# A pre-norm attention and expert-mixture block on one core: the first loads dealt out over two DMA queues, and the first norm's statistics and roots placed ahead of the small steps on decays and mix

## The chip, the cores and the metric

The kernel runs as one launch on one core of a Trainium2 chip. The metric is the time of one execution on the device in microseconds. Engines are named as the profile names them: PE is TensorE (PEld its weight loads), DVE VectorE, ACT ScalarE, POOL GpSimd, SP the engine that issues most DMAs; SPq and ACTq are the issuing of DMAs by SP and ACT.

## What is computed

For x of 2048 rows by 128 values: a layer norm without gain, an attention with 16 heads of 8 values whose scores are multiplied by a mask of decays, a residual; then a second norm and eight experts of 128 to 512 to 128 values, gated by the router's top share of 0.8, and a residual. The attention is the part in question:

```python
m = jnp.mean(x, -1, keepdims=True); v = jnp.var(x, -1, keepdims=True)
xn = (x - m) / jnp.sqrt(v + 1e-5)
q, k, v = proj(Wq, bq), proj(Wk, bk), proj(Wv, bv)        # 16 heads of 8
s = einsum('bhqd,bhkd->bhqk', q, k) / sqrt(8)
dp = clip(decay_params, 0.01, 0.9999)                     # (16, 2)
mix = softmax(mix_weights, -1)                            # (16, 2)
mask = einsum('hnqk,hn->hqk', dp[:, :, None, None] ** abs(t[:, None] - t[None, :]), mix)
x = x + einsum('bhqk,bhkd->bhqd', softmax(s * mask), v).reshape(B, S, 128) @ Wo.T + bo
```

## The kernel before

Each engine has its own program, and the programs meet at semaphores. The 2048 rows stand in 4 quarters of 512 (NB = 4, QB = 512) and 16 tiles of 128 (BT = 4 in a quarter). The decay of a score is built into the operands: for each head the queries and keys are multiplied by exp(log decay x distance from a reference point), in 4 widths plus one plain variant (V = 5, LV = 4). They are made as five 128x512 blocks (`part`), split in a high and a low half, and copied by DMA from `parts` into `stageQ` and `stageK` with other partitions.

**The start.** SP issues the loads of x in four quarters (L371), then the weights, biases and tie table that are wanted late (L374 to L377, semaphore `in_late`), then four copies of ones into `stageK` (L419). ACT issues `cols`, `dec` and `bqk`, each as two DMAs of 64 partitions (every second one) on L628, `mixw` (L629; these seven count on `in_t`), `usum` with the projection weights (L630, `in_w`), and `ident`, `dist`, `absd` (L632, `in_c`). DVE waits for all seven of `in_t` (L1106), clamps the decays (L1107), takes the maximum of the mix weights and subtracts it (L1108, L1110), and only then computes the statistics of each quarter of x (L1088, L1091). It reorders the projection weights (L1115), takes two steps of the softmax of the mix (L1118, L1119), normalises the four quarters (L1095, L1099) and does the other small steps (L1123 to L1132), after which it raises `tables`. ACT takes the logarithm of the decays (L640), the exponential of the mix (L642), the four roots (L645), the four factors of head 0 (L636), and copies the transposed quarters out of PSUM (L653). Each change of function table on ACT is an ACT_TABLE_LOAD.

**From there to the loop.** PE transposes the normalised tiles (L789), multiplies the four quarters by the weights of head 0 (L797), multiplies x by the weights of the values (L808), then the product of head 1 (L797), and fills its time with products whose result nobody reads (L902). ACT adds bias and scale (L664, L670), DVE multiplies the factors in (L1138), ACT and DVE split high and low (L682, L685, L1143; one low part is POOL's, L504). When the five parts of head 0 are made, SP issues 40 copies for head 0 (L357 to L364 queries, L344 and L346 keys), then those of head 1, with the rows of the maxima (L386, L388) in between.

**The loop.** 256 steps, 16 per head: PE makes raw scores eight steps ahead (L826), DVE takes their maxima (L1154, L1161, L1166), PE makes shifted scores (L861, L872), ACT the exponentials (L742), PE the products with the values (L894). After the loop come the output product, the second norm and the experts (L1002 to L1004).

Of the kernel before, what the change touches and what calls it, by code (L numbers as in the profile page):

```python
# [8 lines left out]
ACT = mybir.ActivationFunctionType  # L9
# [8 lines left out]
P = 128  # L18
# [5 lines left out]
NB = S // QB  # L24
BT = QB // P
# [6 lines left out]
LV = len(WIDTHS)  # L32
# [112 lines left out]
def build_program(nc, a, out):  # L145
    ctx = ExitStack()
    with ctx:
# [3 lines left out]
        def sem(name):  # L151
            return ctx.enter_context(nc.semaphore(name))
# [3 lines left out]
        ident = sb("ident", [P, P])  # L156
# [71 lines left out]

        in_x = [sem(f"in_x{i}") for i in range(NB)]
        in_t = sem("in_t")  # L230
        in_c = sem("in_c")
        in_late = sem("in_late")
        in_w, ones_in = sem("in_w"), sem("ones_in")
        first_k = [sem(f"first_k{i}") for i in range(NB)]
# [95 lines left out]

        block = ctx.enter_context(nc.Block())

        def store(sp, i):
            for h in range(2):
                sp.wait_ge(y_done, 2 * i + h + 1)
                c = QB * i + 256 * h
                sp.dma_start(out[c:c + 256, :].rearrange("(t p) e -> p t e", p=P),
                             x1[:, BT * i + 2 * h:BT * i + 2 * h + 2, :]).then_inc(stored, 16)
# [30 lines left out]
        def _(sp):  # L369
            for i in range(NB):  # L370
                sp.dma_start(x[:, BT * i:BT * (i + 1), :],  # L371
                             a["x"][QB * i:QB * (i + 1), :].rearrange("(t p) e -> p t e", p=P)).then_inc(in_x[i], 16)
            for dst, name in ((wv, "wv"), (bvo, "bvo"), (wo, "wo"), (groups, "c_groups")):
                sp.dma_start(dst[:], a[name]).then_inc(in_late, 16)  # L374
            for dst, name in ((wrv, "wr"), (brv, "br"), (b1v, "b1"), (tiev, "c_tie")):
# [246 lines left out]

        @block.scalar
        def _(act):
            for dst, name in ((cols, "c_cols"), (dec, "dec"), (bqk, "bqk")):

                for side in range(2):
                    act.dma_start(dst[side:P - 1 + side:2], a[name].rearrange("(b s r) c -> s b r c", b=NB, s=2)[side])                        .then_inc(in_t, 16)  # L628
            act.dma_start(mixw[:], a["mix"]).then_inc(in_t, 16)  # L629
            act.dma_start(usum[:], a["wqk"].rearrange("p h c -> p (h c)")).then_inc(in_w, 16)  # L630
            for dst, name in ((ident, "c_ident"), (dist, "c_dist"), (absd, "c_absd")):
                act.dma_start(dst[:], a[name]).then_inc(in_c, 16)  # L632
            def factor(k, v):
                if k >= 3 and v == 0:
                    wait_gathered(act, k - 2)
                act.activation(part(k, 1, v), dist[:, QB * v:QB * (v + 1)], ACT.Exp, scale=dec[:, k:k + 1])\  # L636
                    .then_inc(fac_ready, 1)

            act.wait_ge(small, 2)
            act.activation(dec[:], dec[:], ACT.Ln).then_inc(small_act, 1)  # L640
            act.wait_ge(small, 4)
            act.activation(mixw[:], mixw[:], ACT.Exp).then_inc(small_act, 1)  # L642
            for g in range(NB):
                act.wait_ge(bn_done, 2 * BT * (g + 1))
                act.activation(rstd[:, BT * g:BT * (g + 1)], mv[:, BT * g:BT * (g + 1), 1], ACT.Sqrt,  # L645
                               bias=cols[:, 4:5]).then_inc(sqrt_done, 1)
            act.wait_ge(in_c, 16 * 3)
            act.wait_ge(small_act, 1)
            for v in range(LV):
                factor(0, v)  # L650
            for g in range(NB):
                act.wait_ge(transposed, g + 1)
                act.activation(xT[:, QB * g:QB * (g + 1)], quarter[g], ACT.Copy).then_inc(xT_ready, 1)  # L653
            act.wait_ge(tables, 1)

            def projections(k):
# [125 lines left out]

        @block.tensor
        def _(pe):
            pe.wait_ge(in_c, 16 * 3)
            for g in range(NB):
                pe.wait_ge(normed, BT * (g + 1))
                for t in range(BT):
# [296 lines left out]
        def _(dve):  # L1085
            def statistics(src, g, done):
                for t in range(BT * g, BT * (g + 1)):
                    dve.bn_stats(stats[:, t, :], src[:, t, :]).then_inc(done, 1)  # L1088
                dve.wait_ge(done, BT * (2 * g + 1))
                for t in range(BT * g, BT * (g + 1)):  # L1090
                    dve.bn_aggr(mv[:, t, :], stats[:, t, :]).then_inc(done, 1)  # L1091
# [11 lines left out]
                ins.then_inc(small, 1)  # L1103
                dve.wait_ge(small, n)

            dve.wait_ge(in_t, 16 * 7)  # L1106
            next_small(1, dve.tensor_scalar(dec[:], dec[:], 0.01, 0.9999, ALU.max, ALU.min))  # L1107
            next_small(2, dve.tensor_tensor(mixs[:, 0, :], mixw[:, :, 0], mixw[:, :, 1], ALU.max))  # L1108
            for n in range(N):
                next_small(3 + n, dve.tensor_tensor(mixw[:, :, n], mixw[:, :, n], mixs[:, 0, :], ALU.subtract))  # L1110
            for g in range(NB):
                dve.wait_ge(in_x[g], 16)
                statistics(x, g, bn_done)
            dve.wait_ge(in_w, 16)
            dve.tensor_copy(wqk[:].rearrange("p h (r s) -> p h s r", s=2),  # L1115
                            usum[:].rearrange("p (h s r) -> p h s r", h=H, s=2)).then_inc(wqk_ready, 1)
            dve.wait_ge(small_act, 2)
            next_small(5, dve.tensor_tensor(mixs[:, 0, :], mixw[:, :, 0], mixw[:, :, 1], ALU.add))  # L1118
            next_small(6, dve.reciprocal(mixs[:, 1, :], mixs[:, 0, :]))  # L1119
            for g in range(NB):  # L1120
                normalise(xn[:, BT * g:BT * (g + 1), :], x, g, sqrt_done, rstd_ready, normed)
            for n in range(N):
                next_small(7 + n, dve.tensor_tensor(mixt[:, :, 1 + n], mixw[:, :, n], mixs[:, 1, :], ALU.mult))  # L1123
            next_small(9, dve.tensor_scalar(mixs[:, 2, :], mixt[:, :, 1], cols[:, 5:6], cols[:, 1:2],
# [326 lines left out]
```

## Time and profile before

| | us |
|---|---|
| runs | 1000.65, 1004.31, 1004.52 (median 1004.31) |
| the profiled execution | 1002.84 |
| its span in the trace | 1001.0 |

| engine | busy us | share of the span | instructions |
|---|---|---|---|
| PE | 952.6 | 95% | 6660 |
| DVE | 827.2 | 83% | 1496 |
| ACT | 833.2 | 83% | 1590 |
| POOL | 411.3 | 41% | 568 |

The span is the time from the first to the last instruction in the trace; the profiled execution took 1.8 us more than it. Busy shares are averages over stages with different limits, so a stage is read by its own rows.

### The profile page before, as it was taken

Reading aid. Unit: us, or ns where it says so; the run is one execution under the profiler, and the core shown is the slowest. Engines: PE = TensorE matmul, PEld = TensorE weight load, DVE = VectorE, ACT = ScalarE, POOL = GpSimd, SP = SyncE. Lnnn points to the kernel's source line nnn. Section 1 sums busy time; section 2 is a strip of 40 time slices with the busy share of each in tenths; the row PEclk is TensorE's granted clock in tenths of the full one; section 3 lists DMA queues with packets and bytes.
Section 4 is the critical chain, followed back from the end, with each engine's and each line's share of the span. In section 5 each row is a group of like instructions: output and inputs, shape, how many; then the busy total and the mean of one; then the engine's idle time right before and its main releaser. Section 6 shows DMA issues by size and latency. Waiting matters only on the chain.

```text
span 1001.0 us, 19174 instructions
## 1 busy us (share of the span) xinstructions
PE 952.6 (95%) x6660; PEld 527.9 (53%) x6660; DVE 827.2 (83%) x1496; ACT 833.2 (83%) x1590; POOL 411.3 (41%) x568
## 2 busy tenths in 40 slices
PE   2769999999999999999999999999999999999998
PEld 1435454444444454444444444545454378787786
DVE  5768898888888898888888888889798668888875
ACT  4338988989898888989898988888788788898986
POOL 0644444543445444543435454444117304233222
PEclk9858999999999999999999999999999999999999
DMA  3473636262534536352635436354830041405050
GB/s 101 107 151 63 120 65 121 64 119 58 113 81 85 114 62 130 65 104 61 123 68 98 101 66 127 69 112 126 145 128 7 24 66 32 90 17 96 1 96 10
DMA packets 35297, 84.70 MB, mean 85 GB/s; under 512 B 10769, under 2 KB 19857, under 8 KB 28993
## 3 DMA queue, kind: packets, MB, share of 16 engines
q1 hardware_dynamic: 34072, 82.51, 40.6%
q8 instruction: 53, 0.87, 0.4%
q10 hardware_dynamic: 1128, 0.97, 0.3%
q14 instruction: 44, 0.35, 0.1%
HBM read 15.98 MB, written 1.11 MB: 17 GB/s over the span
## 4 chain that ended last, share of the span: by engine, by line
PE 82%; DVE 6%; ACT 6%; issue 3%; DMA 2%; SPq 1%; POOL 0%; ACTq 0%; DVEq 0%; POOLq 0%
PE PV L894 26%; PE B L861 21%; PE A L826 13%; PE B L872 3%; ACT probs L742 3%; PE A L1002 2%; PE B L1002 2%; PE A L1004 2%; PE B L1004 2%; PE A L1003 2%; PE B L1003 2%; PE B L797 2%; PE B L971 1%; PE B L954 1%; ACT hH_t L764 1%
## 5 line engine op out<-in xcount | busy, mean ns | idle before, releaser
L742 ACT ACTIVATE probs<-B 128x512 f32<-128x512 f32 x1024 | 533.2, 600 | 65.6 <-PE B L861 64.8
L1154 DVE TENSOR_REDUCE mx<-A 128x1 f32<-128x1024 f32 x256 | 313.5, 1224 | 107.8 <-PE A L826 106.2
L861 PE MATMUL B<-stageQ,stageK 50*128 50x512 f32 (+2 forms) x1280 | 371.1, 397 | 9.7 <-issue 7.0
L826 PE MATMUL A<-stageK,stageQ 48*128 48x512 f32 (+2 forms) x1536 | 316.6, 383 | 5.6 <-DVE mx L1166 2.8
L861 PEld LDWEIGHTS B<-stageQ,stageK 50*128 50x128 f32 x1280 | 189.5, 191 | 181.5 <-ACT probs L742 110.8
L1161 DVE TENSOR_REDUCE mx<-A 128x1 f32<-128x896 f32 x256 | 276.5, 1080 | 0.0
L894 PE MATMUL PV<-probs,vh 128*32 128x512 f32 x2048 | 275.2, 610 | 0.0
L826 PEld LDWEIGHTS A<-stageK,stageQ 48*128 48x128 f32 x1536 | 190.7, 193 | 29.7 <-DVE mx L1166 5.8
L529 POOL CAST nmp<-nm 128x4 fp32r<-128x4 f32 x64 | 11.9, 186 | 388.9 <-DVE nm L1173 388.9
L872 PE MATMUL B<-ident,dm 64*128 64x64 f32 x512 | 121.5, 237 | 6.0 <-ACT parts L664 4.2
L504 POOL TENSOR_TENSOR parts<-parts 128x512 fp32r<-128x512 f32 x76 | 95.7, 1285 | 25.1 <-ACT parts L685 25.1
L764 ACT ACTIVATE hH_t<-A,b1v 128x512 fp32r<-128x512 f32 x128 | 88.2, 689 | 21.0 <-PE B L1004 11.9
L872 PEld LDWEIGHTS B<-ident,dm 64*128 64x128 f32 x512 | 70.5, 138 | 53.4 <-ACT nmT L725 26.7
L767 ACT ACTIVATE up_t<-A,b1v 128x512 f32<-128x512 f32 x128 | 87.5, 684 | 0.0
L619 POOL TENSOR_TENSOR yacc<-yacc,ytmp 128x512 f32<-128x512 f32 x26 | 44.9, 1727 | 92.1 <-DVE ytmp L1296 92.1
L495 POOL TENSOR_TENSOR parts<-parts,base 128x512 f32<-128x512 f32 x60 | 74.9, 1278 | 7.7 <-ACT parts L636 7.1
L894 PEld LDWEIGHTS PV<-probs,vh 128*32 128x32 f32 x2048 | 40.4, 108 | 60.8 <-issue 34.3
L1166 DVE CUSTOM_DVE_ANT_0 dm<-A,masks 128x128 f32<-128x128 f32 x256 | 71.7, 280 | 0.0
L1330 DVE TENSOR_TENSOR hL_b<-up_t,hH_t 128x512 fp32r<-128x512 f32 x64 | 55.1, 865 | 13.9 <-ACT up_t L767 13.3
L533 POOL TENSOR_TENSOR dm<-dm,nm 128x512 f32<-128x512 f32 x64 | 66.5, 1039 | 0.0
L1330 DVE TENSOR_TENSOR hL_a<-up_t,hH_t 128x512 fp32r<-128x512 f32 x64 | 44.7, 699 | 18.0 <-ACT up_t L767 17.9
L1002 PE MATMUL B<-hH_t,w2h 128*128 128x512 f32 x128 | 50.3, 393 | 0.1
(159 smaller groups left out, 964.5 us busy)
## 6 DMA issues: line engine op xcount, KB each, us to landing
stageK<-parts SPq DMA_DIRECT2D x60, 320.0 KB, 5.4
stageQ<-parts SPq DMA_DIRECT2D x64, 256.0 KB, 3.5
stageK<-parts SPq DMA_DIRECT2D x60, 160.0 KB, 5.7
stageQ<-parts SPq DMA_DIRECT2D x64, 128.0 KB, 3.5
stageQ<-parts SPq DMA_DIRECT2D x64, 64.0 KB, 3.1
stageQ<-nmT SPq DMA_DIRECT2D x256, 4.0 KB
parts<-in_w SPq DMA_DIRECT2D x2, 2048.0 KB, 9.4
gates_a<-scratch SPq DMA_DIRECT2D x2, 1536.0 KB, 15.2
```

The source lines that it names most:

```text
L504: pool.tensor_tensor(part(k, 1, v).bitcast(F32R), part(k, 1, v), part(k, 0, v), ALU.subtract)\
L742: act.activation(probs[:, (BT * t + c) % PROBS, :], B[e % BRING][:, :], ACT.Exp)\
L764: act.activation(hH[g % 4], bank, ACT.Relu, bias=b1v[:, e, c:c + 1])
L767: act.activation(up[g % 4], bank, ACT.Relu, bias=b1v[:, e, c:c + 1]).then_inc(up_out, 1)
L826: return pe.matmul(out_, query_rows(k, i, v, DOT, P * r, P), key_rows(k, j, v, DOT, c0, cn), start=True, stop=True, skip_group_check=True)
L861: return pe.matmul(out_, key_rows(k, j, v, SHIFTED, P * r, P), query_rows(k, i, v, SHIFTED, c0, cn), start=True, stop=True, skip_group_che ...
L872: return pe.transpose(B[(SCORES[t] + 2) % BRING][:, P * r + HALF * h:P * r + HALF * (h + 1)], dm[rows, (t // BT) % 3, r, :], ident[rows, r ...
L894: mm = pe.matmul(PV[32 * c:32 * (c + 1), :], vh[:, k % 2, tiles[c], :], probs[:, (BT * t + c) % PROBS, :], start=(r == 0), stop=(r == BT - 1),
L1002: pe.matmul(bank, w_high, m_high, start=start, stop=False, skip_group_check=True)
L1154: dve.tensor_reduce(mx[:, n % 2, r, 0:1], A[0][:, :], AX.X, ALU.max).then_inc(a_free, 1)
L1161: dve.tensor_reduce(mx[:, n % 2, r, 1:2], A[1][:, 0:896], AX.X, ALU.max).then_inc(a_free, 1)
L1330: dve.tensor_tensor(hL[g % 4], up[g % 4], hH[g % 4].bitcast(F32), ALU.subtract).then_inc(h_ready, 1)
```

## The change

The edits all lie in the first part of each engine's program:

- SP's queue gets, behind the four quarters of x, the loads of `dec` and `bqk` (two DMAs each), `mixw`, `dist` and `absd`, all ahead of the late ones. ACT's queue keeps `ident`, now first and with a semaphore of its own (`in_id`), the two DMAs of `cols` (with `in_cols`) and the projection weights.
- DVE does the statistics of all quarters first, each when its quarter of x has landed; then it waits for `dec`, `bqk` and `mixw` and does the four small steps; then it normalises; the reordering of the weights and the next two small steps come behind the norm.
- ACT waits for `cols` and takes the four roots first, then the logarithm and the exponential; the factor of head 0 for width g comes behind the copy of quarter g.
- PE waits for `ident` alone before its transposes.

```diff
+        def in_turn(eng, dst, name, landed):
+            for side in range(2):
+                eng.dma_start(dst[side:P - 1 + side:2], a[name].rearrange("(b s r) c -> s b r c", b=NB, s=2)[side])\
+                    .then_inc(landed, 16)
...
@@ SP
             for i in range(NB):
                 sp.dma_start(x[:, BT * i:BT * (i + 1), :], ...).then_inc(in_x[i], 16)
+            in_turn(sp, dec, "dec", in_t)
+            in_turn(sp, bqk, "bqk", in_t)
+            sp.dma_start(mixw[:], a["mix"]).then_inc(in_t, 16)
+            for dst, name in ((dist, "c_dist"), (absd, "c_absd")):
+                sp.dma_start(dst[:], a[name]).then_inc(in_c, 16)
             for dst, name in ((wv, "wv"), (bvo, "bvo"), (wo, "wo"), (groups, "c_groups")):
@@ ACT
-            for dst, name in ((cols, "c_cols"), (dec, "dec"), (bqk, "bqk")):
-                for side in range(2):
-                    act.dma_start(...).then_inc(in_t, 16)
-            act.dma_start(mixw[:], a["mix"]).then_inc(in_t, 16)
+            act.dma_start(ident[:], a["c_ident"]).then_inc(in_id, 16)
+            in_turn(act, cols, "c_cols", in_cols)
             act.dma_start(usum[:], a["wqk"].rearrange("p h c -> p (h c)")).then_inc(in_w, 16)
-            for dst, name in ((ident, "c_ident"), (dist, "c_dist"), (absd, "c_absd")):
-                act.dma_start(dst[:], a[name]).then_inc(in_c, 16)
...
+            act.wait_ge(in_cols, 16 * 2)
+            for g in range(NB):
+                act.wait_ge(bn_done, 2 * BT * (g + 1))
+                act.activation(rstd[...], mv[...], ACT.Sqrt, bias=cols[:, 4:5]).then_inc(sqrt_done, 1)
             act.wait_ge(small, 2)
             act.activation(dec[:], dec[:], ACT.Ln).then_inc(small_act, 1)
             act.wait_ge(small, 4)
             act.activation(mixw[:], mixw[:], ACT.Exp).then_inc(small_act, 1)
-            for g in range(NB):
-                act.wait_ge(bn_done, 2 * BT * (g + 1))
-                act.activation(rstd[...], mv[...], ACT.Sqrt, bias=cols[:, 4:5]).then_inc(sqrt_done, 1)
-            act.wait_ge(in_c, 16 * 3)
+            act.wait_ge(in_c, 16 * 2)
             act.wait_ge(small_act, 1)
-            for v in range(LV):
-                factor(0, v)
             for g in range(NB):
                 act.wait_ge(transposed, g + 1)
                 act.activation(xT[:, QB * g:QB * (g + 1)], quarter[g], ACT.Copy).then_inc(xT_ready, 1)
+                factor(0, g)
@@ PE
-            pe.wait_ge(in_c, 16 * 3)
+            pe.wait_ge(in_id, 16)
@@ DVE
-            dve.wait_ge(in_t, 16 * 7)
+            for g in range(NB):
+                dve.wait_ge(in_x[g], 16)
+                statistics(x, g, bn_done)
+            dve.wait_ge(in_t, 16 * 5)
             next_small(1, ...)   # to next_small(4, ...), as before
             for g in range(NB):
-                dve.wait_ge(in_x[g], 16)
-                statistics(x, g, bn_done)
+                normalise(xn[...], x, g, sqrt_done, rstd_ready, normed)
             dve.wait_ge(in_w, 16)
             dve.tensor_copy(wqk, usum).then_inc(wqk_ready, 1)
+            dve.wait_ge(in_cols, 16 * 2)
             dve.wait_ge(small_act, 2)
             next_small(5, ...)
             next_small(6, ...)
-            for g in range(NB):
-                normalise(xn[...], x, g, sqrt_done, rstd_ready, normed)
```

## Rows read from the trace of the kernel before

**Rows 1.** The page: shares of the chain that ended last, by engine.

```profile
PE 82%; DVE 6%; ACT 6%; issue 3%; DMA 2%; SPq 1%; POOL 0%; ACTq 0%; DVEq 0%; POOLq 0%
```

**Rows 2.** The chain of work, 0 to 60 us: start us, us, what.

```profile
4.76 4.22 DMA mixw<-in_mix
...
9.86 0.89 DVE stats L1088 x4
...
15.59 1.12 DVE oT L1099 x4
...
20.47 1.13 PE A L789 x4
21.62 0.61 ACT xT L653
22.27 1.98 PE B L797 x8
```

**Rows 3.** Timeline, 0 to 50 us: start us, us, engine, line, operation, tiles.

```profile
7.20 1.28 ACT L640 ACT_TABLE_LOAD   x1 [7.20 <-issue]
...
9.70 1.28 ACT L642 ACT_TABLE_LOAD   x1
...
11.00 0.23 ACT L642 ACTIVATE mixw<-mixw 128x32 f32<-128x32 f32 x1
...
14.58 0.40 DVE L1115 COPY wqk<-usum 128x512 f32<-128x512 f32 x1
14.69 0.30 ACT L645 ACTIVATE rstd<-mv,cols 128x4 f32<-128x4 f32 x1 [0.87 <-DVE mv L1091]
...
16.30 2.56 ACT L636 ACTIVATE parts<-dist,dec 128x512 f32<-128x512 f16 x4
...
22.36 0.16 DVE L1132 TENSOR_TENSOR sc<-cols 128x1 f32<-128x1 f32 x1
```

**Rows 4.** Line L371, the loads of x: issue ns, first and last start.

```profile
L371 SPq DMA_DIRECT2D parts<-in_x x4: 435/500/507, 0.7 to 2.3; - x4
...
DMA to landing us min/median/max: 3.0/3.9/4.8
```

**Rows 5.** The page's DMA queues, ACT's queue: packets, MB, share.

```profile
q10 hardware_dynamic: 1128, 0.97, 0.3%
```

**Rows 6.** DMA issues, 0 to 45 us: KB, us to landing.

```profile
usum<-in_wqk ACTq DMA_DIRECT2D x1, 256.0 KB, 4.5
```

**Rows 7.** Windows: PE, PEld, DVE, ACT, POOL busy, clock, DMA share, GB/s.

```profile
3.00:4.00 1.00, 0.00 (x0) 0.00 (x0) 0.00 (x0) 0.00 (x0) 0.00 (x0) 1.00 1.08 312
...
80.00:82.00 2.00, 2.00 (x21) 1.17 (x17) 1.45 (x2) 1.79 (x4) 0.00 (x0) 0.78 1.25 229
...
67.30:80.80 13.50, 13.16 (x65) 7.69 (x67) 7.54 (x13) 7.86 (x16) 3.12 (x5) 0.50 0.91 172
```

**Rows 8.** Waits of SP's queue, 0 to 60 us: total us, times, longest.

```profile
SPq L357 <- DVE parts L1143: 20.0, 1, 20.0
```

**Rows 9.** Timeline of SP's queue, 0 to 50 and 68 to 92 us.

```profile
7.51 4.47 SPq L419 DMA_DIRECT2D stageK<-zb  x4
...
77.36 0.61 SPq L388 DMA_DIRECT2D stageQ<-nmT  x1
```

**Rows 10.** The chain of work, 60 to 100 us: start us, us, what.

```profile
60.41 7.01 issue
...
73.12 1.93 PE PV L894 x8
...
77.42 1.93 PE PV L894 x8
...
82.41 0.43 PE B L861
...
89.62 0.99 PE PV L894 x8
...
92.28 0.99 PE PV L894 x8
```

More of the change, by code:

```diff
@@ L230, in build_program @@
         in_t = sem("in_t")
-        in_c = sem("in_c")
+        in_c, in_id, in_cols = sem("in_c"), sem("in_id"), sem("in_cols")
         in_late = sem("in_late")
@@ L624, in _ @@
         def _(act):
-            for dst, name in ((cols, "c_cols"), (dec, "dec"), (bqk, "bqk")):
-                for side in range(2):
-                    act.dma_start(dst[side:P - 1 + side:2], a[name].rearrange("(b s r) c -> s b r c", b=NB, s=2)[side])                        .then_inc(in_t, 16)
-            act.dma_start(mixw[:], a["mix"]).then_inc(in_t, 16)
+            act.dma_start(ident[:], a["c_ident"]).then_inc(in_id, 16)
+            in_turn(act, cols, "c_cols", in_cols)
             act.dma_start(usum[:], a["wqk"].rearrange("p h c -> p (h c)")).then_inc(in_w, 16)
-            for dst, name in ((ident, "c_ident"), (dist, "c_dist"), (absd, "c_absd")):
-                act.dma_start(dst[:], a[name]).then_inc(in_c, 16)
             def factor(k, v):
@@ L637, in factor @@
                     .then_inc(fac_ready, 1)
+            act.wait_ge(in_cols, 16 * 2)
+            for g in range(NB):
+                act.wait_ge(bn_done, 2 * BT * (g + 1))
+                act.activation(rstd[:, BT * g:BT * (g + 1)], mv[:, BT * g:BT * (g + 1), 1], ACT.Sqrt,
+                               bias=cols[:, 4:5]).then_inc(sqrt_done, 1)
             act.wait_ge(small, 2)
@@ L642, in _ @@
             act.activation(mixw[:], mixw[:], ACT.Exp).then_inc(small_act, 1)
-            for g in range(NB):
-                act.wait_ge(bn_done, 2 * BT * (g + 1))
-                act.activation(rstd[:, BT * g:BT * (g + 1)], mv[:, BT * g:BT * (g + 1), 1], ACT.Sqrt,
-                               bias=cols[:, 4:5]).then_inc(sqrt_done, 1)
-            act.wait_ge(in_c, 16 * 3)
+            act.wait_ge(in_c, 16 * 2)
             act.wait_ge(small_act, 1)
-            for v in range(LV):
-                factor(0, v)
             for g in range(NB):
@@ L1111, in _ @@
             for g in range(NB):
-                dve.wait_ge(in_x[g], 16)
-                statistics(x, g, bn_done)
+                normalise(xn[:, BT * g:BT * (g + 1), :], x, g, sqrt_done, rstd_ready, normed)
             dve.wait_ge(in_w, 16)
@@ L1119, in _ @@
             next_small(6, dve.reciprocal(mixs[:, 1, :], mixs[:, 0, :]))
-            for g in range(NB):
-                normalise(xn[:, BT * g:BT * (g + 1), :], x, g, sqrt_done, rstd_ready, normed)
             for n in range(N):
```

## The prediction

> **What bounds the kernel now.** I read the page first. PE is busy 95% of the span and makes 82% of the chain that ended last [rows 1]. That is the loop and the experts, which the change leaves alone. All edits lie in the first 30 us, so the next view is the chain over the first 60 us: there the chain runs over single DMAs and over DVE [rows 2]. A gain made there is a shift of all that follows, if nothing behind it has a limit of its own.
>
> The chain says how the start is spent. The load of the mix weights, last of seven on the semaphore `in_t`, is issued at 4.76 and lands 4.22 us later, at 8.98. Four small DVE steps follow until 9.86, then the statistics of four quarters until 14.58, where the reordering of the weights begins. The first quarter is normalised from 15.59 (its reciprocal starts 0.2 before), the fourth is transposed from 20.47 and copied from 21.62, and the product of head 0 starts at 22.27 [rows 2, 3]. The statistics take 4.72 us there, though x has been in place for long: its first quarter is issued at 0.7 and lands 3.0 us later, at 3.7, its last is issued at 2.3 and lands after 4.8, at 7.1 [rows 4]. So DVE stands idle for 5 us with x at hand, because it waits for the decays and the mix first.
>
> **The change part by part.**
>
> *Statistics first.* A quarter costs 4.72 / 4 = 1.18 us. With landings from 3.7 to 7.1, four of them end at 3.8 + 4.7 = 8.5 if DVE binds, and at 7.1 + 1.2 = 8.3 if the last landing does. Two things alter the landings. The small loads no longer share the DMA engines with x, but `ident` (64 KB) and the projection weights (256 KB) come next to it, and the engines are full by then (share 1.08, 312 GB/s [rows 7]): 0.32 MB at that rate delay the last quarter by 1.0 us at most. I take 8.7 for the end of the statistics, with 8.5 and 9.3 as bounds.
>
> *The small steps.* `mixw` becomes the ninth issue on SP. SP's issues take 0.50 us [rows 4]; with the four on decays and biases it is issued at about 5.1. Its landing behind 1 MB of x in one queue has no row of before. The nearest are its own 4.2 us behind six small loads [rows 2], 4.5 for the projection weights [rows 6], 4.8 for the last of x, and 3.0 from below [rows 4]. That gives 8.1 to 9.9, and 9.3 by the nearest row, the same load. The loads then bind and not the statistics, by about half a microsecond. The small steps cost 9.86 - 8.98 = 0.88 as before, so the reciprocal that opens the norm starts near 10.3 instead of 15.4: 5.1 us earlier.
>
> Here a page of the Trainium skill speaks against the new dealing out. The row first: ACT's queue has 1128 packets [rows 5], which is eight loads of 128 rows, 1024, and 104 more. The page "DMA: Bandwidth & Descriptors" (section "Why a DMA increments its semaphore by 16 and not by 1") says that a DMA runs on the largest k up to 16 that divides the slowest dimension of both sides, and that each engine used posts its own completion. The views of these loads have 4 outermost, so k is 4 for six of the eleven loads and 16 for five: 24 + 80 makes exactly the 104, and the trace agrees. By the same page (section "Queues, rings and completion order") an engine takes a queue's descriptors in order, so decays and biases would now stand behind x on four engines alone.
>
> *The order on ACT.* Eleven DMA issues ended at 7.20, and a table load ran right behind them [rows 3]; four issues end near 3.1, and the table of the roots is in place long before the first statistics. The last root takes 0.30, to 9.0. Then come, in the path of the copies, a table load of 1.28, the logarithm, as long as the exponential's 0.23, a load of 1.28 and the exponential [rows 3]: 3.0 us, to 12.0. The first quarter is normalised at 10.3 + 0.2 + 1.1 = 11.6 and transposed at 11.6 + 1.13 = 12.7 [rows 2], so ACT is free 0.7 us ahead of it. `dist` and `absd`, behind `mixw` on SP, are issued by 6.6 and wanted at 13.3 by the first factor: 6.7 us, where no load of x took more than 4.8 [rows 4].
>
> *The factors between the copies.* Before, the four factors (2.56 us) were done ahead of the last copies [rows 3]. Now a copy (0.61) and a factor (0.64) alternate, 1.25 us a round and a little for the issue, against quarters that come every (20.47 - 15.59 - 1.12) / 3 = 1.25 [rows 2]. The last copy starts up to 0.1 late. The product of head 0 then starts 22.27 - 15.37 = 6.9 behind the reciprocal, plus that 0.1, at 17.3: 5.0 us earlier. Its operand on the other side, the reordered weights, is made behind the norm, at 15.2 + 0.4 = 15.6, which is covered by 1.7. The tables follow: two small steps and two reads (about 0.6 by the stretch from 14.98 to 15.37) and the rest, which took from 20.42 to 22.52 [rows 3], so 18.4. ACT wants them when the product has ended, at 17.3 + 1.98 = 19.3 [rows 2]. The cover is 0.9 us; what exceeds it would be on the path.
>
> *SP's queue* gains seven issues, some 3.7 us: its copies of ones ended at 11.98 and now end near 15.7 [rows 9]. Before, SP then waited 20.0 us for the parts of head 0, until 31.98 [rows 8]; now it waits until 27.0. With 11 us of cover the issues cost nothing. From there on its copies follow one another, with no other wait in the first 60 us [rows 8], and PE's 7.01 us of idleness until 67.42 [rows 10] ends with the last of them. This stretch begins with the parts of head 0 and keeps its length, so the shift passes through it whole.
>
> *The sum.* 1002.84 - 5.0 = 997.8 against the profiled execution. That execution is 1.5 below the median of the runs shown, 1004.31, from which the same shift gives 999.3. The four times spread over 3.9 us, so I predict between the two, 998.6.
>
> **The rivals.**
>
> *The decays land late.* If `mixw`, in the queue behind x, only starts its 4.2 us when x has landed at 7.1, it lands at 11.3 and DVE stands idle again: 2.0 us of the gain are lost, 3.0 stay. 999.8 by the profiled execution, 1001.3 by the median. For it: nothing before had to follow x in one queue. Against it: the same load waited behind six small ones, on engines busy with x, and took 4.2 all the same [rows 2].
>
> *ACT's tables bind.* If a load held the engine for twice its record, the last root at 9.0 would be followed by 2.56 + 0.23 + 2.56 + 0.23, to 14.6, and by four copies and three factors (4.4) to 19.0; the product starts 3.2 us earlier than before, 1001.1 by the median. Against it: the load of 9.70 ends at 10.98 and its function starts at 11.00 [rows 3]. The Trainium skill ("ScalarE: Activation LUTs", section "What ACT_TABLE_LOAD costs") gives 1.38 us of drain beside the 1.28 of the load; the trace shows the 1.28 and none of the drain.
>
> *The clock.* From 67.4 on PE is the bound, busy 13.16 of 13.5 us at 0.50 of the clock, 1.2 GHz, until it rises to 2.4 near 80.9 (mean 0.78 in 80 to 82) [rows 7]. A step takes 77.42 - 73.12 = 4.30 us at the lower level and 92.28 - 89.62 = 2.66 at the upper one [rows 10]: 1.64 a step. If the lower level ends a step later relative to the work, the gain is 3.4, 1000.9 by the median. If it ends earlier, some 1.3 are to be had, since the block of steps that begins at 82.41 [rows 10] wants the rows of maxima issued until 77.97 [rows 9] and landing 3 us later at the least [rows 4]: gain 6.3, 998.0 by the median.
>
> *Slower than before, by the same clock.* Behind 62 us PE would have to stay at 1.2 GHz for over 5.0 / 1.64 = 3 steps more than before. From there it is a loss; seven more steps cost 11.5 and give 1004.31 + 6.5 = 1010.8. For it: the level fell in a stretch of waits, and those now stand differently to each other. Against it: PE is as dense from its first shifted score on as before.
>
> *The shift isn't passed on*, because SP's queue or POOL's parts of head 1 have a limit of their own: 1004. SP's only wait [rows 8] speaks against it.
>
> **How the numbers follow.** Forecast 0.58; late decays 0.13; tables 0.03; the clock with less gain 0.12, with more 0.08; slower 0.03; shift lost 0.03. The forecast's own bounds are 4.4 us of gain (`mixw` at 9.9) and 5.6 (statistics at 8.5 or the loads at 8.1), set against times of before from 1000.65 to 1004.52; with the late decays and the clock either way the range is 995.3 to 1002.0. About 0.5%, here 5.0 us, is what a measurement can tell from no change, and the forecast sits on that bound. A little over half of its chance, 0.32, is faster by more; with the clock's better case and parts of the others where the time of before falls low or high this makes faster 0.45, same 0.52, slower 0.03.
>
> **What would show it.** Statistics from about 3.8 and the first small step at 9.3 show the step on landings. The product of head 0 at 17.3, SP's first copy at 27.0 and the first shifted score at 62.4 show the shift. ACT's exponential ended before the first transposes settles the tables. The end of the lower clock 13.5 us behind the first shifted score plus or minus a step settles the clock. The forecast is wrong if the decays land after 10, or if the steps behind 62 us take another time than before.

## The result, and the profile after

| | before | after |
|---|---|---|
| median of 7 runs each, us | 1000.83 | 995.50 |
| lowest and highest, us | 1000.65 and 1005.62 | 994.6 and 999.35 |
| ratio | | 0.9932, 95% interval 0.9914 to 0.9951 |
| span of the profiled execution, us | 1001.0 | 993.0 |

The change makes the kernel faster: by 0.68%, 6.8 us, by the ratio with its interval, and by 5.3 us between the two medians. The same kernel was timed again in two later comparisons, with ratios 0.9958 (0.9933 to 0.9983) and 0.9953 (0.9931 to 0.9975). The mean of the three is 0.9948, 5.2 us, and none of the intervals reaches 1. The medians of the changed kernel were 995.50, 998.51 and 998.18, against a forecast of 998.6. The likeliest single case had been called no change that can be told, and that was wrong.

The first view is the chain of work of the changed kernel, 0 to 60 us (start us, us, what).

```profile
1.75 5.04 DMA parts<-in_x
6.81 0.88 DVE stats L1094 x4
...
9.27 0.08 DVE dec L1116
...
10.00 0.19 DVE rstd L1101
...
16.25 0.61 ACT xT L658
16.90 1.98 PE B L803 x8
...
26.61 0.64 SPq L363
```

The chain now begins at a load of x and no longer at `mixw` [rows 2]. The norm's reciprocal starts at 10.00 instead of 15.37, the product of head 0 at 16.90 instead of 22.27, and SP's first copy at 26.61 instead of 31.98. Each of these is 5.37 us earlier: from the norm on the start is shifted and not otherwise altered.

Next the timeline of the changed kernel, 0 to 32 us (start us, us, engine, line, operation).

```profile
3.92 0.87 DVE L1094 BATCH_NORM_STATS2 stats<-parts 128x6 f32<-128x128 f32 x4 [3.92 <-DMA parts<-in_x]
...
5.29 1.28 ACT L648 ACT_TABLE_LOAD   x1 [5.29 <-DVE mv L1097]
5.38 0.45 SPq L381 DMA_DIRECT2D mixw<-in_mix  x1
...
6.81 0.87 DVE L1094 BATCH_NORM_STATS2 stats<-parts 128x6 f32<-128x128 f32 x4 [0.44 <-DMA parts<-in_x]
...
9.18 0.15 DVE L1116 TENSOR_SCALAR dec<-dec 128x48 f32<-128x48 f32 x1
...
9.61 1.28 ACT L651 ACT_TABLE_LOAD   x1
...
12.46 0.23 ACT L653 ACTIVATE mixw<-mixw 128x32 f32<-128x32 f32 x1
...
12.68 0.60 ACT L658 ACTIVATE xT<-A 128x512 f32<-128x512 f32 x1
```

DVE begins at 3.92, 0.2 after the 3.7 read from the loads of before [rows 4], and waits once, 0.44 us for the third quarter. The small steps follow the statistics without a wait: decays, biases and `mixw` are there. On ACT the exponential ends at 12.69 and the first copy starts at 12.68, so nothing is left of the room that had been put at 0.7 us.

The chain of the changed kernel, 58 to 105 us, answers to the steps shown of before [rows 10].

```profile
55.05 6.88 issue
61.94 0.76 PE B L867
...
67.64 1.93 PE PV L900 x8
...
71.55 1.07 PE PV L900 x8
...
75.28 0.47 PE B L867
```

PE's idleness ends at 61.94 instead of 67.42, so 5.5 us of the gain are still there. The second block of four steps starts at 75.28 instead of 82.41, which is 7.1: here 1.6 us came on top. The products with the values took 1.93 us once more at 67.64 and 1.07 at 71.55, where before they took 1.93 twice, at 73.12 and 77.42 [rows 10]. The clock rose one step earlier relative to the work: its granted level is 0.50 between 67 and 70 us, 0.73 between 70 and 72, and 1.00 from 72 to 76, where before it was 0.50 from 67 to 76.

The last view sets windows of the four executions of both kernels beside each other. Columns are us, busy us (count) of PE, PEld, DVE, ACT and POOL, granted clock, DMA share, GB/s; before first.

```profile
700.00:712.00 12.00, 10.80 (x79) 5.62 (x72) 8.46 (x17) 7.80 (x16) 1.67 (x4) 0.87 1.04 181
```

After, in the first comparison, the second and the third:

```profile
700.00:712.00 12.00, 11.95 (x97) 5.75 (x95) 9.71 (x16) 9.49 (x19) 1.32 (x3) 1.00 0.79 146
```

```profile
700.00:712.00 12.00, 10.69 (x64) 5.02 (x64) 5.72 (x10) 6.43 (x13) 1.68 (x4) 0.72 0.93 160
```

```profile
700.00:712.00 12.00, 11.14 (x55) 4.84 (x57) 4.86 (x8) 5.79 (x12) 1.49 (x3) 0.57 0.82 156
```

The clock in this stretch was 0.87 before, and 1.00, 0.72 and 0.57 in three executions of one and the same changed kernel, whose spans were 993.0, 998.8 and 997.9. The experts begin behind all 256 steps; their first activation, before and after (line, count, ns, first and last start):

```profile
L764 ACT ACTIVATE hH_t<-A,b1v x128: 661/688/727, 804.4 to 991.6; 128x512 fp32r<-128x512 f32 x128
```

```profile
L770 ACT ACTIVATE hH_t<-A,b1v x128: 662/688/727, 795.8 to 983.6; 128x512 fp32r<-128x512 f32 x128
```

In the other two executions it is at 801.7 and 801.1. So the three are 8.6, 2.7 and 3.3 us earlier there than the trace of before, though their first copy of head 0 was 5.4, 5.3 and 6.6 earlier: between the start and the experts the first gained 3.2 us more, and the other two lost 2.6 and 3.3. What one profiled pair shows beyond the start (8.0 us of span) was not repeated, and isn't put down to the change.

### The profile page after: what moved, and what is told of

The parts are those of the page before. It is cut to its first block, busy times and chain, and to the rows that moved or that the text cites. A ratio compares the mean times of both kernels' runs of the same rounds, so it can differ in the third digit from the quotient of the medians.

```text
span 993.0 us, 19174 instructions
## 1 busy us (share of the span) xinstructions
PE 948.9 (96%) x6660; PEld 525.8 (53%) x6660; DVE 827.7 (83%) x1496; ACT 831.7 (84%) x1589; POOL 411.2 (41%) x568
## 4 chain that ended last, share of the span: by engine, by line
PE 83%; DVE 6%; ACT 5%; issue 3%; DMA 2%; SPq 1%; POOL 0%; ACTq 0%; DVEq 0%; POOLq 0%
PE PV L900 26%; PE B L867 21%; PE A L832 13%; PE B L878 3%; ACT probs L748 3%; PE A L1008 2%; PE B L1008 2%; PE A L1010 2%; PE B L1010 2%; PE A L1009 2%; PE B L1009 2%; PE B L803 2%; PE B L977 1%; PE B L960 1%; ACT usum L739 1%
## 5 line engine op out<-in xcount | busy, mean ns | idle before, releaser
L832 PEld LDWEIGHTS A<-stageK,stageQ 48*128 48x128 f32 x1536 | 188.7, 192 | 30.1 <-DVE mx L1173 5.8
```

The source lines that it names most:

```text
L832: return pe.matmul(out_, query_rows(k, i, v, DOT, P * r, P), key_rows(k, j, v, DOT, c0, cn), start=True, stop=True, skip_group_check=True)
```

## The experiments

"First copy" is the start of SP's first copy of head 0, which is 31.98 in the trace of before and 26.61, 26.68 and 25.34 in three of the changed kernel. Ratios are to the kernel before, with their intervals. In "copies over two queues" and in the third execution of the changed kernel the product of head 0 took 1.1 us instead of 1.9, so their first copies are not to be set beside the others without that 0.9.

| run | first copy, us | ratio |
|---|---|---|
| order alone | 26.46 | 0.9949 (0.9930 to 0.9967) |
| loads alone | 31.44 | 1.0004 (0.9987 to 1.0021) |
| roots last again | 32.07 | 1.0022 (1.0001 to 1.0043) |
| fill ahead of the loop | 26.35 | 0.9954 (0.9934 to 0.9974) |
| changed kernel, second time | 26.68 | 0.9958 (0.9933 to 0.9983) |
| copies over two queues | 26.22 | 0.9956 (0.9934 to 0.9978) |
| weights out of x's way | 26.21 | 0.9952 (0.9926 to 0.9979) |
| both of these | 26.06 | 0.9959 (0.9936 to 0.9982) |
| decays behind the late loads | 28.87 | 0.9976 (0.9955 to 0.9998) |
| factors ahead of the copies | 27.27 | 0.9947 (0.9924 to 0.9970) |
| changed kernel, third time | 25.34 | 0.9953 (0.9931 to 0.9975) |

**The order alone.**

```diff
@@ SP
-            in_turn(sp, dec, "dec", in_t)
-            in_turn(sp, bqk, "bqk", in_t)
-            sp.dma_start(mixw[:], a["mix"]).then_inc(in_t, 16)
-            for dst, name in ((dist, "c_dist"), (absd, "c_absd")):
-                sp.dma_start(dst[:], a[name]).then_inc(in_c, 16)
@@ ACT
-            act.dma_start(ident[:], a["c_ident"]).then_inc(in_id, 16)
             in_turn(act, cols, "c_cols", in_cols)
+            in_turn(act, dec, "dec", in_t)
+            in_turn(act, bqk, "bqk", in_t)
+            act.dma_start(mixw[:], a["mix"]).then_inc(in_t, 16)
             act.dma_start(usum[:], ...).then_inc(in_w, 16)
+            act.dma_start(ident[:], a["c_ident"]).then_inc(in_id, 16)
+            for dst, name in ((dist, "c_dist"), (absd, "c_absd")):
+                act.dma_start(dst[:], a[name]).then_inc(in_c, 16)
```

> The changed kernel with the loads dealt out as before: SP has x and the late loads alone, ACT issues cols, dec, bqk, mixw, usum, ident, dist, absd in the old order. Theory (the order of the DVE and ACT steps carries the gain, the new dealing out of the loads next to nothing): mixw lands at 9.0 as before, the statistics end near 8.6 since x has no usum beside it, the small steps begin at 9.0 against 9.2, and SP's first copy of head 0 starts between 26.4 and 26.8, as in the changed kernel (26.61; 31.98 before). Rival (the dealing out is needed, as ident, usum, dist and absd come too late on ACT's queue): SP's first copy starts at 27.5 or later.

Measured on the timeline, 0 to 24 us:

```profile
9.02 0.19 DVE L1116 TENSOR_SCALAR dec<-dec 128x48 f32<-128x48 f32 x1 [0.46 <-DMA mixw<-in_mix]
...
9.87 0.18 DVE L1101 RECIPROCAL rstd<-rstd 128x4 f32<-128x4 f32 x1
...
16.76 1.93 PE L803 MATMUL B<-xT,wqk 128*32 128x512 f32 x8 [0.69 <-ACT xT L658]
```

The small steps start at 9.02, the norm at 9.87, the product at 16.76: all a little earlier than in the changed kernel. The order of the steps carries the whole gain. `mixw` is 0.46 us late here, landing at 9.0 as before, but the statistics end 0.7 earlier (8.56 against 9.27). In this kernel the weights are issued behind the small loads and not at 2.95 beside x; whether that is the cause is taken up with the run that moves them.

**The loads alone.** The loads of the changed kernel, with the old order on DVE and ACT:

```diff
@@ DVE
-            for g in range(NB):
-                dve.wait_ge(in_x[g], 16)
-                statistics(x, g, bn_done)
             dve.wait_ge(in_t, 16 * 5)
             ...
-            for g in range(NB):
-                normalise(...)
+            for g in range(NB):
+                dve.wait_ge(in_x[g], 16)
+                statistics(x, g, bn_done)
             ...
             next_small(6, ...)
+            for g in range(NB):
+                normalise(...)
@@ ACT: Ln and Exp ahead of the four roots, the four factors ahead of the copies
```

> The kernel before with the loads dealt out anew and nothing else: DVE does the small steps ahead of the statistics and ACT the roots behind the exponential, as before. Theory (the dealing out alone moves only the landing of mixw, from 8.98 to 8.34): all behind it comes 0.6 us earlier, SP's first copy at 31.3, time down by 0.6 us, which can't be told from no change. Rival (the loads were the bound of the start): SP's first copy at 29 or earlier.

The chain of this kernel, 0 to 40 us:

```profile
5.40 3.06 DMA mixw<-in_mix
...
31.44 0.64 SPq L363
```

`mixw` lands at 8.46, 3.06 us after its issue, behind 1 MB of x in the same queue. The first copy moves by 0.54 us and the time by nothing that can be told.

**The roots last again.**

```diff
-            for g in range(NB):
-                act.wait_ge(bn_done, 2 * BT * (g + 1))
-                act.activation(rstd[...], mv[...], ACT.Sqrt, bias=cols[:, 4:5]).then_inc(sqrt_done, 1)
             act.wait_ge(small, 2)
             act.activation(dec[:], dec[:], ACT.Ln).then_inc(small_act, 1)
             act.wait_ge(small, 4)
             act.activation(mixw[:], mixw[:], ACT.Exp).then_inc(small_act, 1)
+            for g in range(NB):
+                act.wait_ge(bn_done, 2 * BT * (g + 1))
+                act.activation(rstd[...], mv[...], ACT.Sqrt, bias=cols[:, 4:5]).then_inc(sqrt_done, 1)
```

> The changed kernel with the four roots on ACT behind the logarithm and the exponential again; DVE's order stays. Theory (roots stand in the path, a table load costs its 1.28 us there and the start is passed on whole): logarithm at 9.6, load, exponential to 11.4, load of the roots' table to 12.7, first root 13.0, so the norm begins at 13.0 instead of 10.0, SP's first copy at 29.6, PE's first shifted score at 64.9 instead of 61.94, time 3.0 us above the changed kernel, apart from the end of the lower clock. Rival (the front is not passed on whole, SP's queue has a limit of its own): the first shifted score moves by less than 2.5 us.

The timeline, 3 to 23 us:

```profile
9.53 1.28 ACT L647 ACT_TABLE_LOAD   x1 [9.53 <-DVE mixs L1117]
...
12.62 1.28 ACT L652 ACT_TABLE_LOAD   x1
...
14.32 0.18 DVE L1101 RECIPROCAL rstd<-rstd 128x4 f32<-128x4 f32 x1 [4.46 <-ACT rstd L652]
...
17.62 1.28 ACT L642 ACT_TABLE_LOAD   x1
```

The whole gain is gone: the first copy is at 32.07, 5.46 us behind the changed kernel, and the ratio is above 1. The 3.0 us expected were too few by two table loads. The first one (L647) did not run ahead of the wait, as it had before at 7.20 [rows 3], but behind it at 9.53; and a fourth (L642) is needed between the first copy and its factor. So a DVE order that puts the statistics first is worth nothing without the roots first on ACT. This is also the largest check on the start being passed on: 5.46 us at the first copy are 0.55%, and between the ratios there are 0.74 points (1.0022 against 0.9948, the mean of the three), the same within the intervals. Why the ratio lies 0.2% above the kernel before, with a first copy only 0.09 later, no run shows; its interval begins at 1.0001.

**The fill ahead of the loop.**

```diff
                 if scores:
                     ...
+                    if t == 0:
+                        busy(6)
                     if r == 0:
                         pe.wait_ge(shifted[i], 16 * LV * (k + 1))
```

> The changed kernel with six more 128x512 products on PE whose result nobody reads, put into its idle 6.88 us ahead of the first shifted score (55.05 to 61.94). They take about 1.06 us each at 1.2 GHz, 6.4 us in all, so they end before the wait does. Theory (what is left of the gain over the front's 5.4 us is the clock: each step of the loop at 1.2 GHz costs 1.6 us more than at 2.4, and where the clock rises depends on how busy PE was): the clock rises before or within 3.5 us of the first shifted score instead of 9.1 us behind it, two to three steps become short, and the time falls by 2 to 3.5 us, less what the copies of the maxima's rows then hold up. Rival (these first steps wait for the copies on SP's queue, not for PE): the clock rises earlier and the time stays within 1 us.

Windows, with the changed kernel's rows first and those of the fill behind them:

```profile
62.00:67.00 5.00, 4.78 (x26) 3.74 (x27) 3.23 (x5) 3.90 (x8) 1.24 (x2) 0.50 0.93 198
```

```profile
62.00:67.00 5.00, 4.57 (x35) 2.42 (x33) 4.49 (x7) 4.73 (x10) 2.03 (x4) 1.00 0.80 174
...
72.00:75.00 3.00, 0.47 (x5) 0.04 (x1) 1.07 (x4) 0.35 (x1) 1.75 (x4) 1.00 0.63 120
```

And the chain of the fill, 54 to 90 us:

```profile
71.91 3.01 DMA stageQ<-nmT
74.92 0.04 issue
74.96 0.63 PE B L867
```

The clock is at 2.4 GHz from before the first shifted score, and the first steps are short. But then PE stands idle, 0.47 us busy of 3, until the rows of the second block's maxima land at 74.92. The second block starts at 74.96, against 75.28 without the fill. So the theory was right that the clock can be had earlier and wrong about the time, where the rival held: the ratio is that of the changed kernel within the intervals. The next bound is SP's queue, which issues back to back from 61.6 to 72.5 and has the rows of the maxima last. It also shows what was to be had at the most from the clock in the profiled pair: the fill's start was itself 0.26 us earlier, so the changed kernel already had all but 0.1 us of it.

**The changed kernel again, twice.** No edit.

> The changed kernel once more, unchanged, beside new runs of the kernel before. Its front is 5.4 us shorter (SP's first copy at 26.61 instead of 31.98), which is 0.54%; the first comparison gave a ratio of 0.9932, 6.8 us. Theory (the ratio's excess over the front is where the two levels of the clock happened to change in a few runs, not the change): the ratio comes nearer to 0.9946, between 0.993 and 0.996, SP's first copy lies again within 0.3 us of 26.6. Rival (the earlier front also makes the clock rise earlier in the loop every time): the ratio stays at or below 0.993 and the clock rises less than 10 us behind the first shifted score again.

> The changed kernel a third time, in another job. Theory (the front's 5.3 us are the change's effect, all else is the clock's and has no fixed sign): the ratio lies between the first two, 0.9932 and 0.9958, and the three together near 0.9947; SP's first copy within 0.3 us of 26.6. Rival (the first comparison's 6.8 us were the change): ratio of 0.9935 or less.

The ratios came at 0.9958 and 0.9953, the first copy at 26.68 and at 25.34. The excess of the first comparison was not repeated. Of the rival one half did come: in the second execution the clock rose one step into the loop again (products with the values 1.93 us at 67.92, 1.05 at 71.76), in the third only behind two such steps. So the earlier rise also stood in the trace of a comparison whose ratio is 0.9958, and doesn't by itself give 0.9932. The 25.34 was not expected: 0.4 us come from earlier statistics, and the rest from one group of products. The third execution, then the first one, PE groups by form, 16 to 19 us:

```profile
L803 PE MATMUL B<-xT,wqk 128*32 128x512 f32 x8 | 1.1, 604 | 0.7 <-ACT xT L658 0.7
```

```profile
L803 PE MATMUL B<-xT,wqk 128*32 128x512 f32 x8 | 1.9, 1062 | 0.7 <-ACT xT L658 0.7
```

The product of head 0, which is on the path, took 1.1 instead of 1.9 us. The granted clock reads 1.00 in both traces between 16 and 18 us, so that the clock is the cause is inferred from the durations: the same group for a later head takes 1.86 us at 44.35, where the granted clock is 0.50, and 0.86 at 97.04, where it is 1.00.

**The copies of head 0 over two queues.**

```diff
@@ SP
-            for b in range(NB):
+            for b in (0, 2):
                 queries(sp, 0, b, gq[0][b])
                 first_keys(sp, b)
@@ ACT
             powers(0)
+            act.wait_ge(parts_ready, V)
+            for b in (1, 3):
+                queries(act, 0, b, gq[0][b])
+                first_keys(act, b)
             powers(1)
```

> The changed kernel with the copies of head 0 for blocks 1 and 3 (queries and keys, 16 of the 40) issued by ACT, which stands idle from 29.3 on, in place of SP. Theory (between the parts of head 0 and the first shifted score SP's queue is the bound, 40 copies at 0.63 us, and the raw scores behind it): SP's last copy of head 0 is issued near 42 instead of 52, the rows of the first maxima by 52 instead of 61, DVE's eight first steps from 36.3 at 2.34 us become the bound, the first shifted score comes at 54 to 56 instead of 61.94, and the time falls by 5 to 7 us more, to a ratio of 0.987 to 0.990. Rival (the copies wait for the DMA engines, not for the issuing): the first shifted score moves by less than 2 us.

DMA issues of the changed kernel, 26 to 46 us, and then of this one (KB each, median us to landing):

```profile
stageK<-parts SPq DMA_DIRECT2D x3, 192.0 KB, 2.7
```

```profile
stageK<-parts SPq DMA_DIRECT2D x2, 192.0 KB, 6.1
stageK<-parts ACTq DMA_DIRECT2D x2, 192.0 KB, 7.9
```

Two of its issues on the timeline, 26 to 46 us, and its chain, 40 to 66 us:

```profile
28.18 1.99 ACTq L368 DMA_DIRECT2D stageQ<-parts  x1
...
37.36 0.81 SPq L352 DMA_DIRECT2D stageK<-parts  x1
```

```profile
35.02 8.23 issue
43.25 0.81 PE A L836 x2
...
62.84 0.32 PE B L871
```

The theory failed, and the rival held. The copies of 192 KB take 6 to 8 us to land instead of 2.7; the DMA engines' share is 1.0 to 1.1 between 30 and 46 us. The issues grow too, from about 0.6 us to as much as 1.99, so the 40 copies are issued in 21.4 us instead of 26.2, and not in half the time. The first raw score waits for the twelve copies of block 0, which SP issues in both kernels. The last of them is issued at 37.36 instead of 33.73, and the score starts at 43.25 instead of 35.75: half of the 7.5 us is issuing, half is landing. The keys and queries of later blocks are under way on the same engines at that time. The first shifted score starts at 62.84 instead of 61.94. The page "DMA: Bandwidth & Descriptors" of the Trainium skill (section "Issuing engines are not separate DMA queues") says that DMAs from all engines interleave on the same 16 DMA engines and that a second issuer saves only issue time; the trace agrees on the sharing, with 7.9 against 2.7 us, and even of the issue time only 4.8 us were saved. The run shows one more thing: raw scores that start 7.5 us later cost 0.9 us at the first shifted score, so 6.6 us of slack lie in this stretch.

**The weights out of x's way, and both edits together.**

```diff
@@ SP, behind absd
+            sp.dma_start(usum[:], a["wqk"].rearrange("p h c -> p (h c)")).then_inc(in_w, 16)
@@ ACT
-            act.dma_start(usum[:], a["wqk"].rearrange("p h c -> p (h c)")).then_inc(in_w, 16)
...
-                factor(0, g)
+                if g == 1:
+                    factor(0, 0)
+            for v in range(1, LV):
+                factor(0, v)
```

> The changed kernel with the projection weights loaded by SP behind absd instead of by ACT beside x, and of the factors of head 0 one behind the second copy and three behind the last. Theory (the weights beside x delayed its third quarter, which cost DVE 0.44 us, and ACT's exponential ends just as the first quarter is transposed): the statistics follow one another without a wait and end at 8.7 instead of 9.27, the norm begins at 9.5 instead of 10.0, SP's first copy at 26.1 instead of 26.61; time 0.5 us below the changed kernel, too little to be told by times. Rival (the weights beside x cost nothing): SP's first copy within 0.15 us of 26.6.

> Both edits together: projection weights behind absd on SP and factors behind the copies, and blocks 1 and 3 of head 0's copies issued by ACT. Theory: both gains add, the first shifted score at 53.5 to 55.5, a ratio of 0.986 to 0.990 against the kernel before, the fastest of all. Rival (one bound takes the other's place): not below the two queues alone.

The waits of DVE in the kernel with the weights moved, 0 to 10 us:

```profile
DVE stats L1097 <- DMA parts<-in_x: 4.1, 1, 4.1
```

One wait instead of two: the third quarter is no longer late. The norm begins at 9.61 and the first copy comes at 26.21, 0.4 earlier, close to what was expected. But the third execution of the changed kernel, with the weights beside x, has no late quarter either. Its timeline, 0 to 24 us:

```profile
8.77 0.16 DVE L1116 TENSOR_SCALAR dec<-dec 128x48 f32<-128x48 f32 x1
```

Its small steps start at 8.77 and its norm at 9.59, as early as with the weights moved. Of the eight executions with the weights beside x and the statistics first, six show the wait (0.26 to 0.87 us) and two do not; of the three with the weights elsewhere none does. That speaks for the theory and doesn't prove it. The same start alone, executed five times (the changed kernel three times, the fill, the two queues), had its norm between 9.59 and 10.47, so one trace can't tell 0.4 us. From the norm to the first copy it is 16.60 us in this kernel and 16.61 in the changed one, so the new place of the factors brought nothing. With the queues divided as well, the first shifted score is at 62.4 and the ratio 0.9959; the rival held, one bound takes the other's place. No version was found that beats the changed kernel by times.

**The decays behind the late loads.**

```diff
@@ SP
-            in_turn(sp, dec, "dec", in_t)
-            in_turn(sp, bqk, "bqk", in_t)
-            sp.dma_start(mixw[:], a["mix"]).then_inc(in_t, 16)
             for dst, name in ((dist, "c_dist"), (absd, "c_absd")): ...
             for dst, name in ((wv, "wv"), (bvo, "bvo"), (wo, "wo"), (groups, "c_groups")): ...
+            in_turn(sp, dec, "dec", in_t)
+            in_turn(sp, bqk, "bqk", in_t)
+            sp.dma_start(mixw[:], a["mix"]).then_inc(in_t, 16)
```

> The changed kernel with dec, bqk and mixw behind dist, absd and the four late loads in SP's queue. mixw is then issued near 7.9 instead of 5.4 and lands between 11.0 and 12.1 instead of 8.3. Theory (from the end of the statistics on, each microsecond by which the decays come late is one on the path, and none before): DVE stands idle from 9.2 to the landing, the small steps start 1.8 to 2.9 us later, SP's first copy comes at 28.4 to 29.5 instead of 26.6, and the ratio is 0.9965 to 0.998. Rival (the waits behind the start take it up): SP's first copy at 27.5 or earlier.

The timeline, 0 to 24 us:

```profile
9.01 0.46 SPq L385 DMA_DIRECT2D mixw<-in_mix  x1
...
11.41 0.19 DVE L1116 TENSOR_SCALAR dec<-dec 128x48 f32<-128x48 f32 x1 [2.00 <-DMA mixw<-in_mix]
...
12.27 0.18 DVE L1101 RECIPROCAL rstd<-rstd 128x4 f32<-128x4 f32 x1
```

DVE waits 2.00 us for `mixw`, the norm starts 2.27 later than in the changed kernel and the first copy 2.26 later. A microsecond of lateness here is a microsecond at the end of the start. The ratio, 0.9976, lies where the theory had it, though its interval also takes in that of the changed kernel.

**The factors ahead of the copies.**

```diff
             act.wait_ge(small_act, 1)
+            for v in range(LV):
+                factor(0, v)
             for g in range(NB):
                 act.wait_ge(transposed, g + 1)
                 act.activation(xT[...], quarter[g], ACT.Copy).then_inc(xT_ready, 1)
-                factor(0, g)
```

> The changed kernel with the four factors of head 0 on ACT ahead of all copies, as before. Theory (the exponential ends at 12.7, just as the first quarter is transposed, so ACT has no room left): factors until 15.3, four copies until 17.7, the product of head 0 at 17.8 instead of 16.90 and SP's first copy at 27.5 instead of 26.6. Rival (the place of the factors costs nothing, as before the change): the product within 0.2 us of 16.9.

The timeline, 0 to 24 us:

```profile
10.43 0.18 DVE L1102 RECIPROCAL rstd<-rstd 128x4 f32<-128x4 f32 x1
...
13.03 2.54 ACT L642 ACTIVATE parts<-dist,dec 128x512 f32<-128x512 f16 x4
15.48 2.03 ACT L660 ACTIVATE xT<-A 128x512 f32<-128x512 f32 x4
...
17.56 1.93 PE L804 MATMUL B<-xT,wqk 128*32 128x512 f32 x8 [0.92 <-ACT xT L660]
```

The product starts at 17.56 and the first copy comes at 27.27, near the 17.8 and 27.5 expected, but for another reason. The norm itself began 0.43 later in this execution, by a later third quarter of x. From the norm to the product it is 7.13 us against 6.90. The place of the factors is worth 0.23 us, because four copies in a row take 2.03 us, not 2.4.

## Why the prediction was right or wrong

**The verdict.** The mechanism, a start that is shortened on DVE and ACT and passed on whole, was right, and its size nearly so: three comparisons put the gain at 6.8, 4.2 and 4.7 us, and the trace of the first puts the start's part at 5.37, where 5.0 had been forecast. Two steps failed. The first is the term of the small steps, the landing of `mixw` at 9.3, with the statement that the loads bind and not the statistics. The second is the reading that a gain of 0.50% lies on the bound of what a measurement can tell, which gave no change 0.52 and faster 0.45. The intervals reach only 0.19 to 0.25 points to either side of the ratios, so a gain of 0.5% was clear of no change in all three.

**The time.** The forecast of 998.6 was taken from a time of before of 1003.6, between the profiled execution and the median of three runs. In the first comparison the median of before was 1000.83. Of the 3.1 us by which 995.50 lies below the forecast, 2.8 are this base and 0.3 the change. In the two later comparisons, with 1003.93 and 1004.78 for before, the medians came within 0.5 us of 998.6; that closeness is partly luck, as medians of one kernel here differ by 3 us.

**The landing of `mixw`** was the mis-sized term. The prediction had it issued at 5.1 and took 4.2 us from there, the row of the same load [rows 2]. In the kernel with the loads alone it was issued at 5.40, took 3.06 and landed at 8.46. In the kernel with the order alone, where it stands behind six small loads in ACT's queue as before, it took 4.20 again. Why it is quicker in SP's queue no run shows: x had not all landed when it was issued, since DVE still waited for the third quarter at 6.8. In none of the nine executions with this place of `mixw` and the statistics first did DVE wait for it.

**The statistics** were put at 8.7 and ended at 9.27. They and not the loads bound the start. The third quarter of x landed 0.44 us too late for DVE; the projection weights beside it are the likely cause, but two executions with them there have no such wait. The errors partly made up for each other: the small steps began at 9.18 instead of 9.3.

**The norm** was to begin at 10.3 and began at 10.00. The small steps took 0.82, not 0.88, and 9.3 + 0.88 is 10.2, so 0.1 of the 10.3 is a slip in the sum. The spread of the executions (9.59 to 10.47) is wider than this whole difference: what the traces contradict is which wait binds, not the tenths.

**The copies and factors** were to make the last copy 0.1 late. The product starts 6.90 behind the reciprocal, as before: no lateness. These terms, 0.12 for the start of the small steps, 0.06 for their length, the slip of 0.1 and the 0.1 here, are the 0.4 us by which the 5.0 fell short of 5.37.

**The order on ACT** held, with less room. The exponential ended at 12.7, not 12.0: the last root came at 9.6 and not at 9.0, since the statistics ended later. The table load of the roots did not run ahead of the wait but at 5.29, behind the first statistics, which cost nothing as the norm needs no root before 10. In the run with the roots last the same habit cost 1.28 us in the path.

**The tables and SP's queue** were covered, as said. DVE's last small step ended at 18.0 and ACT wanted it at 18.9. SP waited 11.4 us for the parts of head 0.

**The shift passed on** whole to the first shifted score: 61.94, where 62.4 had been given for 5.0 us.

**The rivals.** Late decays did not come: decays, biases and `mixw`, all in SP's queue behind x, had landed by 8.46 in the kernel with the loads alone. The run that forced them to be late by 2.0 us paid 2.26 at the first copy, so their price was right. The tables' drain did not show: in the changed kernel, too, the load of 9.61 is followed by its logarithm at 10.91. The clock's rival was real in kind and size: in the first trace, and again in the second, the clock rose a step earlier relative to the work, in the first for 1.6 us, which is the price given for a step, 1.64; in the third it did not. The prediction had limited such a gain to 1.3 by the rows of the maxima. The fill shows where that bound lies: at 74.96 with a first copy 5.63 us earlier than before, so 82.41 - 5.63 - 74.96 = 1.8 us were to be had there, not 1.3. Whether the change makes the earlier rise more likely stays open. What the prediction left out is the clock between 700 and 712 us, where executions of one kernel differ.

## What to carry to other kernels

Where an engine waits for several small loads before work that needs only the first large one, put the large one's work first: here that alone moved SP's first copy by 5.5 us, the new dealing out of the loads alone by 0.5, and both together by no more than 5.4. Look at each engine that the moved step hands on to, for with the statistics first on DVE but the roots last on ACT, nothing of the gain was left. Where a landing is bounded by several rows (here 8.1 to 9.9), work out which wait binds at either end, for at the lower end it was another one. And before calling a gain too small to be told, look at how far repeated times of the kernel scatter and how many there will be.

## What the runs showed of the hardware

The granted clock between 700 and 712 us was 1.00, 0.72 and 0.57 in three executions of the same kernel, with the experts' first activation at 795.8, 801.7 and 801.1 us. Two executions of one kernel can thus differ by several microseconds.

A group of eight products of 128x512 took 1.9 us (1062 ns each) in one execution of the changed kernel and 1.1 us (604 ns) in another, at the same place, while the granted clock read 1.00 in both: in this stretch the column doesn't tell the two levels apart.

A table load on ACT stood ahead of the wait of its function in one kernel (7.20, function at 9.44 after the wait) and behind it in another (9.53, with two waits in a row ahead of it instead of one). Whether the number of waits decides it was not tried.

Copies of 192 KB between partitions that took 2.7 us to land from one queue took 6.1 and 7.9 from two, while the DMA engines' share stood at 1.0 to 1.1, and single issues took up to 1.99 us instead of some 0.6.
